# An oscillator's state for the prefix scan in PSUM instead of SBUF, and its clip at another place

**Profile.** One profiled execution on the slowest core, in us unless ns is written; L12 is line 12 of the kernel. 1 busy time (PEld: TensorE's weight loads), 2 busy tenths in 40 slices (PEclk: granted clock), 3 DMA queues, 4 the chain that ended last, 5 costly groups with the idle time before them and its releaser, 6 DMA issues.

```text
span 697.2 us, 40786 instructions; the slowest of 8 cores (694.0 to 697.2 us)
## 1 busy us (share of the span) xinstructions
PE 599.6 (86%) x16006; PEld 521.3 (75%) x16006; DVE 515.9 (74%) x3352; ACT 232.6 (33%) x1122; POOL 347.8 (50%) x1372
## 2 busy tenths in 40 slices
PE   7899764688989889988888899999999988988773
PEld 3346543588888888888888889899999888888661
DVE  4564757878888877887777787777777899886745
ACT  2455242223535234423222334332233323332211
POOL 4579794544545444554444454445445455452310
PEclk9999855555555555555555555555555555555557
DMA  6940000000000000000000000000000000000000
GB/s 160 303 145 3 0 2 2 2 5 5 5 5 3 5 5 5 5 4 5 4 4 5 5 5 5 4 5 5 5 5 5 5 5 4 5 5 12 1 1 8
DMA packets 4724, 13.40 MB, mean 19 GB/s; under 512 B 946, under 2 KB 2290, under 8 KB 4404
## 3 DMA queue, kind: packets, MB, share of 16 engines
q1 hardware_dynamic: 4384, 10.60, 5.2%
q10 hardware_dynamic: 148, 0.20, 0.1%
HBM read 10.54 MB, written 0.26 MB: 15 GB/s over the span
## 4 chain that ended last, share of the span: by engine, by line
PE 60%; DVE 11%; ACT 7%; issue 5%; POOL 0%; DVEq 0%; POOLq 0%; ACTq 0%
PE s_ps L1501 28%; PE s_ps L1520 11%; ACT r_th L1399 6%; PE s_ps L1590 5%; PE s_ps L1629 4%; DVE r_later L1725 4%; PE s_ps L1606 2%; PE s_ps L2169 2%; DVE r_last_q L1722 2%; PE s_ps L1491 1%; PE s_ps L2122 1%; PE s_ps L2207 1%; ACT c_n L1464 1%; PE s_ps L1619 1%; PE s_ps L2148 1%
## 5 line engine op out<-in xcount | busy, mean ns | idle before, releaser
L1501 PE MATMUL s_ps<-r_th,w_c_mid 128*128 128x2 bf16 x2048 | 176.9, 170 | 45.5 <-ACT r_th L1399 45.0
L1501 PEld LDWEIGHTS s_ps<-r_th,w_c_mid 128*128 128x128 bf16 x2048 | 135.9, 104 | 72.5 <-ACT r_th L1399 65.7
L1501 PE MATMUL s_ps<-r_th,w_c_hi 128*128 128x2 bf16 x2048 | 166.7, 165 | 0.0
L1520 PE MATMUL s_ps<-hidden,w_hh_hi 128*128 128x2 bf16 x1536 | 145.5, 165 | 3.3 <-DVE hidden L1751 3.3
L1520 PE MATMUL s_ps<-hidden,w_hh_mid 128*128 128x2 bf16 x1536 | 145.3, 165 | 0.0
L1399 ACT ACTIVATE r_th<-r_later 128x4 f32<-128x4 f32 x384 | 79.9, 208 | 192.9 <-DVE r_later L1725 190.9
L1501 PEld LDWEIGHTS s_ps<-r_th,w_c_hi 128*128 128x128 bf16 x2048 | 141.4, 107 | 0.6
L1520 PE MATMUL s_ps<-c_h_mid,w_hh_hi 128*128 128x2 bf16 x1536 | 134.6, 165 | 0.0
L1342 POOL TENSOR_TENSOR r_scaled<-r_coef,r_later 128x8 f32<-128x8 f32 x384 | 78.7, 205 | 110.3 <-DVE r_later L1712 109.9
L1501 PE MATMUL s_ps<-r_th_mid,w_c_hi 128*128 128x2 bf16 x2048 | 126.5, 166 | 0.8 <-DVE r_th_mid L1700 0.3
L1520 PEld LDWEIGHTS s_ps<-hidden,w_hh_hi 128*128 128x128 bf16 x1536 | 122.0, 104 | 3.9 <-DVE hidden L1751 3.6
(11 more groups left out here) (355 smaller groups left out, 1661.2 us busy)
## 6 DMA issues: line engine op xcount, KB each, us to landing
l_w<-in_w_gate_up SPq DMA_DIRECT2D x1, 1408.0 KB, 19.0
g_w_f<-in_gate_w SPq DMA_DIRECT2D x1, 768.0 KB, 7.3
g_w_f<-in_up_w SPq DMA_DIRECT2D x1, 768.0 KB, 9.3
g_w_f<-in_down_w SPq DMA_DIRECT2D x1, 768.0 KB, 10.9
g_ih<-in_w_ih SPq DMA_DIRECT2D x1, 768.0 KB, 12.9
c_w<-in_w_hh SPq DMA_DIRECT2D x1, 768.0 KB, 14.3
l_qkv<-in_w_qkv SPq DMA_DIRECT2D x1, 768.0 KB, 21.2
l_w<-in_w_down SPq DMA_DIRECT2D x1, 704.0 KB, 20.4
```

What stands on the lines that cost most here:

```text
L1501: return nc.tensor.matmul(out[:, n * B:(n + 1) * B], w[:, m, n * P:(n + 1) * P], x[:, m], start=False, stop=True, skip_group_check=True)
L1520: mm = nc.tensor.matmul(out, w[:, k, c * P:(c + 1) * P], x, start=False, stop=True, skip_group_check=True)
```

**Starting point.**

| what | us |
|---|---|
| time, median of 3 runs (lowest to highest) | 699.53 (699.23 to 700.75) |
| the profiled execution's own time | 699.27 |
| its span on the slowest core, core 4 | 697.2 |
| spans of all 8 cores | 694.0 to 697.2 |
| TensorE matmuls busy in it | 599.6 |
| VectorE busy | 515.9 |
| GpSimd busy | 347.8 |
| ScalarE busy | 232.6 |
| first and last matmul of the oscillator's coupling | 110.0 and 633.9 |

**Reference program.**

```python
def _derivative(q, p, drive, coupling, bias):
    i_couple = jnp.tanh(q) @ coupling.T
    dq = q - q ** 3 / 3.0 - p + drive + i_couple + bias
    dp = EPSILON * (q + ALPHA - BETA * p)
    return (dq, dp)
...
    dq1, dp1 = _derivative(q, p, drive, coupling, bias)
    dq2, dp2 = _derivative(q + 0.5 * DT * dq1, p + 0.5 * DT * dp1, drive, coupling, bias)
    dq3, dp3 = _derivative(q + 0.5 * DT * dq2, p + 0.5 * DT * dp2, drive, coupling, bias)
    dq4, dp4 = _derivative(q + DT * dq3, p + DT * dp3, drive, coupling, bias)
    q_next = q + DT / 6.0 * (dq1 + 2 * dq2 + 2 * dq3 + dq4)
    p_next = p + DT / 6.0 * (dp1 + 2 * dp2 + 2 * dp3 + dp4)
    q_next = jnp.clip(q_next, -CLAMP, CLAMP)
    p_next = jnp.clip(p_next, -CLAMP, CLAMP)
```

**Patch.** The places of q for stages 1 to 3 move from the SBUF tile `later` to two PSUM banks (6 and 7), and the unclipped q of a step's end from `last_q` to PSUM (`opening_q`). Tanh and the scan read q there, and the update writes it there. Behind tanh of stages 1 and 2 ScalarE copies q to `later`, from which GpSimd's `run` and VectorE's `third` read it; they, and the scans of these stages, wait for the copy. The gate, up and down products of a tile, which had banks 6 and 7, go to those of the cell's gates that the tile's own gates will use later. `clipped_q` runs in the next step's opening stage, behind the rest of tanh and ahead of the scan. The scan stands behind the rest of tanh in every stage.

```diff
-        last_q, third_pair = sb("r_last_q", [P, W]), sb("r_third", [P, 2, W])
+        third_pair = sb("r_third", [P, 2, W])
...
-        FIELD_BANK, RZ_BANK, N_BANK, GATE_BANK, UP_BANK = 0, 2, 4, 6, 7
-        gate_ps, up_ps = (ps[:, b, 0:FC * N].rearrange("p (c n) -> p c n", c=FC) for b in (GATE_BANK, UP_BANK))
-        down_ps = ps[:, GATE_BANK, 0:2 * N].rearrange("p (c n) -> p c n", c=2)
+        FIELD_BANK, RZ_BANK, N_BANK, Q_BANK = 0, 2, 4, 6
+
+        def gate_ps(tile):
+            return ps[:, RZ_BANK + tile % 2, 0:FC * N].rearrange("p (c n) -> p c n", c=FC)
+
+        def up_ps(tile):
+            return ps[:, N_BANK + tile % 2, 0:FC * N].rearrange("p (c n) -> p c n", c=FC)
+
+        def down_ps(tile):
+            return ps[:, N_BANK + tile % 2, 0:2 * N].rearrange("p (c n) -> p c n", c=2)
+
+        def places(i):
+
+            return ps[:, Q_BANK + i % 2, i // 2 * W * STEPS:(i // 2 + 1) * W * STEPS].rearrange("p (w s) -> p w s", s=STEPS)
+
+        opening_q = ps[:, Q_BANK, 3 * W * STEPS:3 * W * STEPS + W]
...
-                    pool.wait_ge(state_ready, 4 * t + 1)
+                    pool.wait_ge(copied, 2 * t + 1)
                     TT(run[:], pair(t, 1), pair(t, 0), ALU.subtract).then_inc(run_ready, 1)
...
-                q = last_q[:] if i == 0 and t > 0 else q_record(t, i)[:, :, AT_H]
+                q = places(i)[:, :, AT_H] if i else opening_q if t > 0 else first[:, row(0), 1, :, AT_H]
                 nc.scalar.activation(th[:], q, ACT.Tanh).then_inc(tanh_ready, 1)
+                if i in (1, 2):
+                    if t > 0 and i == 1:
+                        act.wait_ge(third_ready, t)
+                    nc.scalar.activation(later[:, t % 2 * 3 + i - 1, 1, :, AT_H], q, ACT.Copy).then_inc(copied, 1)
...
-                if tile > 0:
-                    pe.wait_ge(added_ready, tile)
+                if tile > 1:
+                    pe.wait_ge(h_ready, (tile - 1) * TILE)
                 pe.wait_ge(a_ready, tile + 1)
...
             def inputs(tile):
 
-                if tile > 1:
-                    pe.wait_ge(h_ready, (tile - 1) * TILE)
+                pe.wait_ge(added_ready, tile + 1)
...
+                if i in (1, 2):
+                    dve.wait_ge(copied, 2 * t + i)
                 if i:
                     dve.wait_ge(state_ready, 4 * t + i)
...
-                    h_record(t, i + 1).rearrange("p w s -> p (w s)"), q_record(t, i).rearrange("p w s -> p (w s)"),
+                    h_record(t, i + 1).rearrange("p w s -> p (w s)"),
+                    (places(i) if i else first[:, row(t), 1]).rearrange("p w s -> p (w s)"),
                     terms_of(t, i).rearrange("p w s -> p (w s)"), 0.0, M, AD).then_inc(sum_ready, 1)
...
-                    STT(out=last_q[:], in0=field(t, i), scalar=A[i], in1=total, op0=M, op1=AD).then_inc(state_ready, 1)
+                    STT(out=opening_q, in0=field(t, i), scalar=A[i], in1=total, op0=M, op1=AD).then_inc(state_ready, 1)
                 else:
                     spread = [P, W, STEPS // 2]
-                    STT(out=q_record(t, i + 1)[:, :, 1:STEPS:2], in0=field(t, i).unsqueeze(2).broadcast_to(spread),
+                    STT(out=places(i + 1)[:, :, 1:STEPS:2], in0=field(t, i).unsqueeze(2).broadcast_to(spread),
                         scalar=A[i], in1=total.unsqueeze(2).broadcast_to(spread), op0=M, op1=AD).then_inc(state_ready, 1)
...
                 dve.wait_ge(state_ready, 4 * t + 4)
+                if t + 1 < S:
+                    dve.wait_ge(tanh_ready, 4 * t + 5)
...
-                STT(out=q_record(t + 1, 0)[:, :, 1:STEPS:2], in0=last_q[:].unsqueeze(2).broadcast_to(spread), scalar=CLAMP,
+                STT(out=first[:, row(t + 1), 1, :, 1:STEPS:2], in0=opening_q.unsqueeze(2).broadcast_to(spread), scalar=CLAMP,
...
-                dve.wait_ge(state_ready, 4 * t + 2)
+                dve.wait_ge(copied, 2 * t + 2)
                 dve.wait_ge(run_third_ready, t + 1)
                 STT(out=third_pair[:], in0=pair(t, 2), scalar=2.0 / 3, in1=run_third[:], op0=M,
...
                     if now < S:
-                        if i % 2 and not wide:
-                            polynomials(now, i)
                         tanh_rest(now, i)
+                        if i == 0 and now > 0:
+                            clipped_q(now - 1)
...
-                        if i % 2 == 0 or wide:
-                            polynomials(now, i)
+                        polynomials(now, i)
...
-                    if now < S and i == 3:
+                    if now == S - 1 and i == 3:
                         clipped_q(now)
```

More of the change, by code:

```diff
@@ L1117, in issue @@
     def issue(slot):
-        found = ahead[0] <= slot
         while ahead[0] <= slot:
@@ L1121, in issue @@
             ahead[0] = next(instructions, math.inf)
-        return found
     return issue
@@ L1210, in h_record @@
             return first[:, row(t), 0] if i == 0 else fourth[:] if i == 4 else later[:, t % 2 * 3 + i - 1, 0]
-        def q_record(t, i):
-            return first[:, row(t), 1] if i == 0 else later[:, t % 2 * 3 + i - 1, 1]
         def terms_of(t, i):
@@ L1230, in scan_stage @@
         sum_ready, places_ready = sem("r_sum_ready"), sem("r_places_ready")
+        constants_ready, copied = sem("r_constants_ready"), sem("r_copied")
         run_ready, run_third_ready, third_ready = sem("r_run_ready"), sem("r_run_third_ready"), sem("r_third_ready")
@@ L1246, in scan_stage @@
         block = ctx.enter_context(nc.Block())
-        PREP, PLACES = 6, 5 + 2 * len(A)
+        PREP, PLACES = 6, 3 + 2 * len(A)
         w_f, magic = tiles["g_w_f"], magic_of(last)
@@ L1374, in _ @@
             pool.memset(first[:, :, 1, :, 4:8:2], 1.0).then_inc(places_ready, 1)
-            pool.memset(later[:, :, 1, :, 0:4:2], 0.0).then_inc(places_ready, 1)
-            pool.memset(later[:, :, 1, :, 4:8:2], 1.0).then_inc(places_ready, 1)
             for i, a in enumerate(A):
@@ L1578, in gate_up @@
             def gate_up(tile):
-                if tile > 0:
-                    pe.wait_ge(added_ready, tile)
+                if tile > 1:
+                    pe.wait_ge(h_ready, (tile - 1) * TILE)
                 pe.wait_ge(a_ready, tile + 1)
-                for w, out, signal in ((gate_w, gate_ps, gate_done), (up_w, up_ps, up_done)):
+                for w, out, signal in ((gate_w, gate_ps(tile), gate_done), (up_w, up_ps(tile), up_done)):
                     if w is up_w:
@@ L1600, in down @@
                 pe.wait_ge(fuse_ready, tile + 1)
+                out = down_ps(tile)
                 for x in (f_hi, f_mid):
@@ L1605, in down @@
                         for c in range(FC):
-                            mm = nc.tensor.matmul(down_ps[:, n], down_w[:, c, n * P:(n + 1) * P], x[:, c, :],
+                            mm = nc.tensor.matmul(out[:, n], down_w[:, c, n * P:(n + 1) * P], x[:, c, :],
                                                   start=n == 0 and c == 0 and x is f_hi, stop=True,
@@ L1661, in _ @@
             nc.vector.memset(lowest_q[:], -CLAMP).then_inc(prep, 1)
+            for i in range(1, 4):
+                nc.vector.memset(places(i)[:, :, 0:4:2], 0.0).then_inc(constants_ready, 1)
+                nc.vector.memset(places(i)[:, :, 4:8:2], 1.0).then_inc(constants_ready, 1)
             nc.vector.memset(lowest_h[:], -KAPPA * (CLAMP - SHIFT)).then_inc(prep, 1)
@@ L1703, in polynomials @@
             def polynomials(t, i):
+                if i in (1, 2):
+                    dve.wait_ge(copied, 2 * t + i)
                 if i:
                     dve.wait_ge(state_ready, 4 * t + i)
+                    if t == 0:
+                        dve.wait_ge(constants_ready, 6)
                 elif t:
@@ L1785, in gate_scaled @@
                 dve.wait_ge(gate_done, tile + 1)
-                TT(gate[:], gate_ps, per_feature(half_gs, FC), M).then_inc(gate_ready, 1)
+                TT(gate[:], gate_ps(tile), per_feature(half_gs, FC), M).then_inc(gate_ready, 1)
             def up_scaled(tile):
                 dve.wait_ge(up_done, tile + 1)
-                TT(up[:], up_ps, per_feature(us, FC), M).then_inc(up_ready, 1)
+                TT(up[:], up_ps(tile), per_feature(us, FC), M).then_inc(up_ready, 1)
             def gated_silu(tile):
@@ L1804, in down_scaled @@
                 dve.wait_ge(down_done, tile + 1)
-                TT(added[:], down_ps, per_feature(ds_, 2), M).then_inc(added_ready, 1)
+                TT(added[:], down_ps(tile), per_feature(ds_, 2), M).then_inc(added_ready, 1)
             def new_x(tile):
@@ L1876, in tiles_at @@
             def tiles_at(now, i, jobs):
-                found = False
                 for tile in range(TILES):
@@ L1882, in tiles_at @@
                         jobs[at](tile)
-                        found = True
-                return found
             def before(t, i):
@@ L1909, in _ @@
                         dve.wait_ge(weights_done, DECAY + H // 2)
-                    wide = beside(4 * now + i)
```

(5 more changed lines are left out.)

**After the run.** The kernel now needs 2.9% more time.

The changed kernel took 719.59 us (718.84 to 720.92, four runs), the kernel before 699.38 us beside it: 1.0288 times as long, 95% interval 1.0266 to 1.031. The forecast was 692.5 us.

What follows compares the result with a forecast made beforehand. The prediction took the serial oscillator chain, with TensorE waiting for tanh in 217 of 512 stages, as the bound. Its terms gave 699.5 - 12.3 + 5.1 = 692.3 us; it predicted 692.5, range 683 to 703.

Steps and rivals of the forecast that it cites:

- stand behind tanh, where it is mostly idle: The two new copies of q on ScalarE: claimed to fall where ScalarE is mostly idle; no time was added for them.
- The clip's price: Opening stage: clip ahead of the scan delays it 0.21 us, estimated loss 0.04 us a step, 5 us in 128 steps.
- it just fits: Opening stage: the delayed scan ends 0.51 us behind the rest of tanh, where the update followed at 0.55.
- The gain from tanh: Oscillator stages: tanh from PSUM takes 169 ns instead of 208, 0.039 us off the chain, together about 12 us.
- the 217 stages in which TensorE waits for tanh: Of 512 oscillator stages, those where TensorE's weight loads sat idle 65.7 us; full gain there, 8.5 us.
- The way to the other side: Scan loop last in every step, or a longer update write into PSUM: 0.13 us a step lost, 704 us; slower 0.28.

**Why the prediction was wrong.**

The forecast was 692.5 us by three terms (their sum gives 692.3): 12.3 us saved because tanh reads q from PSUM, 5.1 us lost because the clip delays the scan of a step's opening stage, and nothing for the two copies of q a step on ScalarE. Measured: 719.6 us against 699.4.

**The main cause is a wait that was not priced: GpSimd's `run` waits for ScalarE's copy of q.** The prediction said that the copies "stand behind tanh, where it is mostly idle". That is right for ScalarE, whose busy time even fell, from 232.6 to 230.5 us. But the copy has a reader. `run`, GpSimd's difference of two stages' q for the step's sum, stands in GpSimd's program ahead of the product for the linear terms of stage 2, and before it could start once the update had written q: on average 0.22 us behind the update's end. Now it starts 0.15 us behind the end of the copy, which itself stands behind tanh: 0.42 us behind the update's end. There was little room for that, since in the kernel before the product started within 0.10 us of the scan's end, where the bare hand-over is 0.08, in only 31% of the steps. Worked out over the steps of the traces, the product of stage 2 starts 0.22 us behind the end of stage 1's scan instead of 0.13, and the terms, the scan and the update of stage 2 follow it: that stage takes 1.166 us instead of 1.044. With this wait alone taken out of the changed kernel (its part of the sum left out) it took 705.5 us, 14.1 less; with the clip back at the step's end and the opening q (the unclipped q that a step opens with) back in SBUF as well, taking it out was worth 17.6 us (714.3 to 696.8). Both are a little too high, as `run` then did not wait for the update either. With such a copy and the wait for it alone put into the kernel before, that one took 720.7 us instead of 699.1.

**The clip's price was about right, by a sum with a gap in it.** The prediction let the opening scan end 0.51 us behind the start of the rest of tanh (VectorE's second bf16 part), ahead of the update at 0.55: "it just fits". It left out the hand-over from scan to update: where the scan comes last the update starts about 0.11 us behind the scan's end, so 0.51 became 0.61. The opening stage grew by 0.050 us. With the clip alone moved in the kernel before, that kernel lost 7.7 us; putting the clip and the opening q back gained the changed kernel 5.2 us, and 8.8 us once `run` no longer waited. 5.1 us had been forecast.

The changed kernel lets the clip wait for tanh, as both read the opening q in one PSUM bank. The Trainium skill, page "PSUM — Partial Sum Buffer", section "PSUM bank collisions raise a hardware error", says that two engines must not use one bank in the same partitions at the same time, reads included. No run here lets the two meet.

**The gain from tanh was too large by far.** Tanh itself did nearly as predicted, 174 ns instead of 208, where 169 had been taken. The update's write into PSUM was taken as free and takes 183 ns instead of 175, so that 0.026 of the 0.034 us are left. The Trainium skill, page "VectorE: DVE Perf Modes", section "The TRN2 errata — SBUF-src ops pay a fixed extra latency per instruction", gives ScalarE a fixed 224 cycles at 1.2 GHz from SBUF and 172 from PSUM, by estimate 43 ns between them; the trace has 34. But with only the places of stages 1 to 3 in PSUM and neither delay, the kernel took 696.8 us, 3.3 us less than the kernel before beside it (700.1), where three quarters of 12.3 would be 9.2. The prediction gave the full gain to the 217 stages in which TensorE waits for tanh, and a third of it to the others. Set side by side stage by stage over steps 2 to 125, that kernel and the one before show where the gain came and where not. Stage 1 took 0.022 us less in the 80 steps in which TensorE had waited for tanh there, and 0.002 less in the other 44. Stage 3 took 0.030 less in 34 such steps and 0.015 less in the other 90. Stage 2 gained 0.002 us at most in either kind, and 53 of the waits lie in it. So the term asked what ends TensorE's wait, and not what the update waits for: in the kernel before, the update of stage 2 started within 0.15 us of the scan's end in 70% of the steps, that of stage 3 in 27% and that of stage 1 in 12%, so that in stage 2 a sooner field mostly found the scan not ready. The prediction had put the way from scan to scan at 1.00 us, as long as a stage, and used it against the clip but not against the gain.

One more cost goes with the copies and was left out. The scans of stages 1 and 2 wait for the copy too. In the changed kernel they start 0.13 us behind the end of GpSimd's terms in 119 and 121 of 124 steps, and never sooner; in the kernel before it was 0.10 us in 60 and 41 of them. In stage 3, whose scan reads PSUM too but waits for no copy, it stayed at 0.10. That the wait makes these 0.03 us is not shown, as no run takes it out, and what the shorter tanh would be worth by itself stays open.

The way to the other side that the prediction named, a scan loop that is last in every step, was the right kind: after the change the update follows the scan within 0.15 us in 81 to 87% of the steps, whichever the stage. It was priced at 704 us, with the clip or a longer write as its cause and no price for `run`.

The loss splits like this: 699.4, less 3.3 for the shorter tanh and what else is left of the change, plus 17.6 for the wait of `run`, plus 5.2 for the clip and the opening q, makes 718.9 us; 719.6 was measured. The parts are differences between neighbouring kernels, so they add up by themselves but for the 0.7 us between the two times of the kernel before. The sum is no test of the split. In the other order the two delays are 8.8 and 14.1 us, as each hides part of the other.

**What to carry to other kernels.**

When data moves to a memory that an engine cannot or shall not read from, and a copy brings it there, price the reader of the copy and not the copier: write down when the value was ready for it before, when it will be after, and what stands behind it in that engine's program. Where two chains meet in one instruction, here field and scan in the update, shortening one is worth at most the other's slack; the row that names what the meeting instruction waited for, and how often, says how much that is. And put the hand-over, measured from a place where that producer does come last, into every sum that "just fits".

**What the runs showed of the hardware.**

- The prefix scan of 128x32 took 224 ns with its factor in PSUM and 224 ns with all in SBUF; the update took 183 ns writing 128x16 into PSUM and 175 into SBUF. The Trainium skill, page "VectorE: DVE Perf Modes", section "The TRN2 errata — SBUF-src ops pay a fixed extra latency per instruction", gives VectorE 62 more fixed cycles from PSUM than within SBUF, by estimate 65 ns at 0.96 GHz. The small ones here do not show it: 161 ns with the field read from PSUM (L1722 before), 167 with all in SBUF (L1779 before).
- Hand-overs differ by pair: about 0.035 us from a VectorE update's end to ScalarE's tanh, in SBUF and in PSUM alike, 0.08 us from a scan's end to GpSimd's product, 0.15 us from ScalarE's copy to GpSimd's `run`, and 0.10 to 0.12 us from a scan's end to the VectorE update that reads it. From GpSimd's terms to the VectorE scan that follows at once it is 0.10 us, and 0.13 in the stages of the changed kernel in which the scan waits for a ScalarE copy as well, though in stage 2 that copy ends 0.22 us ahead of the terms on average.
